# Queries and keys projected transposed, split in three bf16 pieces and stacked through scratch memory; the attention cut in ten packs with a new TensorE order

## The diff under test

The weights' columns are reordered so that one matrix product gives a half of the dimensions of 8 or 16 heads on 128 partitions with 256 tokens in the free direction; the keys are projected twice, with their halves swapped the second time. VectorE multiplies by cosine and sine (and adds the bias in the same instruction in the first layer), GpSimd adds, ScalarE and VectorE split the result in three bf16 pieces. The pieces are stored to scratch DRAM, and six transfers a group load the stack of 96 rows from there. The transposes, the copies out of PSUM and the bias products are gone. `q` and `k` now belong to the attention stage. There a pack is at most 512 columns wide (10 packs a group after 6 steps of up to 1024), units have four banks after three, scores three banks of one after two of two, there are six probability tiles of 512 after three of 1024, the values' product reads `v` directly, TensorE's order is given by two tables, and the loop over groups is written out.

```diff
-          "s_rest2", "s_low", "s_turn01", "s_take01", "s_turn23", "s_take23", "s_take_k"]
+A_HOPS = ["a_rstd", "a_apply", "a_turn", "a_high", "a_low", "p_q0a", "p_q0b", "p_q1a", "p_q1b", "p_ka", "p_kb", "p_va",
+          "p_vb", "r_hi", "r_lo", "r_mid", "r_end"]
...
+            psQ = [b.ps(f"psQ{n}", [P, 2, QUART]) for n in range(2)]
+            psV = b.ps("psV", [P, 2, P])
...
+            def keep(m):
+
+                quarter, u = m // 3, m % 3
+                at = slice(quarter * QUART, (quarter + 1) * QUART)
+                sp.wait_ge(s_low, m + 1)
+                for part, piece in enumerate(pieces[m % 3]):
+                    if u < 2:
+                        sp.dma_start(io["q_parts"][part, u, :, :, at].rearrange("f p t -> p f t"), piece[:]
+                                     ).then_inc(s_keep[m % 3], 16)
+                    else:
+                        sp.dma_start(io["k_parts"][part, :, at], piece[:, 0, :]).then_inc(s_keep[m % 3], 16)
+
+            def kept():
+                for n in range(3):
+                    sp.wait_ge(s_keep[n], 16 * PARTS * (NB // 2))
...
+            def rope_high(i, u):
+                if i % 2 == 0:
+                    return
+                m = 3 * (i // 2) + u
+                width = 2 if u < 2 else 1
+                act.wait_ge(s_turned, adds(m + 1))
+                if m >= 3:
+                    act.wait_ge(s_keep[m % 3], 16 * PARTS * (m // 3))
...
+            def rope_add(i, u):
+                if i % 2 == 0:
+                    return
+                m = 3 * (i // 2) + u
+                pool.wait_ge(s_rope, ropes(m + 1))
+                if m >= 3:
+                    pool.wait_ge(s_low, m - 2)
+                c, s_, out = t_cos[m % 2], t_sin[m % 2], turned[m % 3]
+                if u < 2:
+                    nc.gpsimd.tensor_tensor(out[:, 0, :], c[:, 0, :], s_[:, 1, :], ALU.subtract).then_inc(s_turned, 1)
+                    nc.gpsimd.tensor_tensor(out[:, 1, :], c[:, 1, :], s_[:, 0, :], ALU.add).then_inc(s_turned, 1)
+                else:
+                    nc.gpsimd.tensor_tensor(out[:, 0, :], c[:, 0, :], s_[:, 0, :], ALU.add).then_inc(s_turned, 1)
...
-            def a_rope(i):
-                dve.wait_ge(s_qkv, i + 1)
-                qk = psQ[:, 0:QW + KW].rearrange("p (h d) -> p h d", d=HD)
...
-            def take(i, u):
-                dve.wait_ge(s_stp, i * (QK_HEADS // 8) + u + 1)
-                if u < NH // 8:
-                    dst, src = attn["q"][0:STACK, 8 * u:8 * u + 8, i * P:(i + 1) * P], psS[u % 2][0:STACK, :, :]
-                else:
-                    dst, src = attn["k"][0:STACK, :, i * P:(i + 1) * P], psK[0:STACK, :, :]
-                nc.vector.tensor_copy(dst, src).then_inc(s_ste_dve, 1)
...
+            def rope(i, u):
+                if i % 2 == 0:
+                    return
+                quarter = i // 2
+                m = 3 * quarter + u
+                at = slice(quarter * QUART, (quarter + 1) * QUART)
+                dve.wait_ge(s_qk, m + 1)
+                if m >= 2:
+                    dve.wait_ge(s_turned, adds(m - 1))
+                out, c, s_ = psQ[m % 2], t_cos[m % 2], t_sin[m % 2]
+                if u == 2:
+                    for half, (dst, table) in enumerate(((c, cosk), (s_, sink))):
+                        if bias:
+                            nc.vector.scalar_tensor_tensor(out=dst[:, 0, :], in0=out[:, half, :],
+                                                           scalar=bqk[:, 4 + half:5 + half], in1=table[:, at],
+                                                           op0=ALU.add, op1=ALU.mult).then_inc(s_rope, 1)
+                        else:
+                            nc.vector.tensor_tensor(dst[:, 0, :], out[:, half, :], table[:, at], ALU.mult).then_inc(s_rope, 1)
+                    return
+                for dst, table in ((c, cos), (s_, sin)):
+                    if bias:
+                        for half in range(2):
+                            nc.vector.scalar_tensor_tensor(out=dst[:, half, :], in0=out[:, half, :],
+                                                           scalar=bqk[:, 2 * u + half:2 * u + half + 1],
+                                                           in1=table[:, at], op0=ALU.add,
+                                                           op1=ALU.mult).then_inc(s_rope, 1)
+                    else:
+                        nc.vector.tensor_tensor(dst[:], out[:], table[:, at].unsqueeze(1).to_broadcast([P, 2, QUART]),
+                                                ALU.mult).then_inc(s_rope, 1)
+
+            def rope_rest(i, u):
...
-            def turn_stack(i, u, out):
-                for j in range(8):
-                    last = nc.tensor.transpose(out[0:STACK, j, :],
-                                               stack[i % 2][:, 8 * u + j, :, :].rearrange("p s d -> p (s d)"),
-                                               identb[:])
-                last.then_inc(s_stp, 1)
...
+            def parts_of(i, u, half):
+                if i % 2 == 0:
+                    return
+                quarter = i // 2
+                m = 3 * quarter + u
+                if half == 0:
+                    if m == 0:
+                        pe.wait_ge(s_w_lo, len(splits))
+                    if u == 0:
+                        pe.wait_ge(s_n_lo, i + 1)
+                    if m >= 2:
+                        pe.wait_ge(s_rope, ropes(m - 1))
+                at = slice((2 * u + half) * P, (2 * u + half + 1) * P)
+                hi, lo = n_hi[quarter % 2], n_lo[quarter % 2]
+                for k in range(KC):
+                    for j, (wt, a) in enumerate(((wq_hi, hi), (wq_hi, lo), (wq_lo, hi))):
+                        last = nc.tensor.matmul(psQ[m % 2][:, half, :], wt[:, k, at], a[:, k, :],
+                                                start=(k == 0 and j == 0), stop=(k == KC - 1 and j == 2))
+                if half == 1:
+                    last.then_inc(s_qk, 1)
...
-STEPS = []
-for _c in range(S // 512):
-    _q0 = 512 * _c
-    for _kb in range(0, 4 * _c, 2):
-        STEPS.append((_c, [(_kb, _q0, 512, 0), (_kb + 1, _q0, 512, 512)]))
-    _d = 4 * _c
-    STEPS.append((_c, [(_d, _q0, 512, 0), (_d + 1, _q0 + 128, 384, 512), (_d + 3, _q0 + 384, 128, 896)]))
-    STEPS.append((_c, [(_d + 2, _q0 + 256, 256, 0)]))
-N_STEPS = len(STEPS)
...
-UNITS_WITH_STEP = [11, 7, 8, 9, 9, 4]
-TURN = 4
-AHEAD = sum(UNITS_WITH_STEP[TURN:])
-assert sum(UNITS_WITH_STEP) == N_UNITS and len(UNITS_WITH_STEP) == N_STEPS
-P_BUFS = 3
-assert N_STEPS % P_BUFS == 0
-U_BUFS = 3
...
+PACKS = [(0, [(0, 0, 512, 0)]), (0, [(3, 384, 128, 0), (1, 128, 384, 128)]), (0, [(2, 256, 256, 0)])]
+PACKS += [(1, [(kb, 512, 512, 0)]) for kb in range(5)]
+PACKS += [(1, [(7, 896, 128, 0), (5, 640, 384, 128)]), (1, [(6, 768, 256, 0)])]
+N_PACKS = len(PACKS)
+FIRST_HALF = 3
+DIAGONAL = [n for n, (c, tiles) in enumerate(PACKS) if tiles[0][0] >= 4 * c]
...
+UNITS_AFTER = [(1, 1, 1, 1), (2, 1, 1, 1), (1, 2, 1, 1), (1, 0, 1, 3), (0, 1, 2, 2), (1, 1, 1, 1), (2, 1, 1, 1),
+               (1, 1, 2, 0), (2, 1, 2, 1), (1, 1, 1, 2)]
+VALUES_AT = {(1, 0, 0): 2, (2, 0, 1): 1, (4, 2, 1): 2, (5, 2, 1): 2, (8, 0, 1): 2, (9, 1, 1): 1}
+LAG = 2
+TURN_AT = (8, 2, 0)
+AHEAD = 13
+BEFORE_TURN = AHEAD + sum(sum(row) for row in UNITS_AFTER[:TURN_AT[0]]) + sum(UNITS_AFTER[TURN_AT[0]][:TURN_AT[1]]) - N_UNITS
+assert sum(sum(row) for row in UNITS_AFTER) == N_UNITS and sum(VALUES_AT.values()) == N_PACKS and BEFORE_TURN >= 0
+P_BUFS = 6
+U_BUFS = 4
 assert N_UNITS % U_BUFS == 0
+E_BUFS = 3
...
-        psE = [b.ps(f"psE{n}", [P, 1024]) for n in range(2)]
...
+        psE = [b.ps(f"psE{n}", [P, 512]) for n in range(E_BUFS)]
...
-        def over_groups(eng, prologue, body):
-
-            prologue()
-            body(0)
-            with eng.Fori(1, NKV - 2) as g:
-                body(g)
-            body(NKV - 2)
-            body(NKV - 1)
...
+            def load(g):
+
+                c, h0 = g // 4, 4 * (g % 4)
+                row = 0
+                for part in range(PARTS):
+                    copies = PARTS - part
+                    q_rows = io["q_parts"][part, c].rearrange("f (d h) t -> (f d) h t", h=2 * NKV)[:, h0:h0 + REP, :]
+                    k_rows = io["k_parts"][0:copies].rearrange("a (r g) t -> r a g t", g=NKV)[:, :, g, :]
+                    into = slice(row, row + copies * HD)
+                    sp.dma_start(q[into, g * REP:(g + 1) * REP, :].rearrange("p h t -> p (h t)"),
+                                 q_rows.rearrange("r h t -> r (h t)").unsqueeze(1).to_broadcast([HD, copies, REP * S])
+                                 ).then_inc(s_stack[g], 16)
+                    sp.dma_start(k[into, g, :], k_rows).then_inc(s_stack[g], 16)
+                    row += copies * HD
...
+            for g in range(4):
+                load(g)
+            rows(0)
+            for g in range(NKV):
+                if g >= 1:
                     store(g - 1, 1)
```

(141 more changed lines are left out.)

457 lines of the change are left out of this document (184 added, 273 removed).

## The program it belongs to

```python
x = x + _layernorm(_L0_attn_ref(_layernorm(x, axis=-1), L0_attn_w_qkv, L0_attn_b_qkv, L0_attn_w_dense, L0_attn_b_dense), axis=-1)
x = x + _layernorm(_L0_ffn_ref(_layernorm(x, axis=-1), L0_ffn_router_weight, L0_ffn_router_bias, L0_ffn_expert_bias), axis=-1)
x = x + _layernorm(_L1_attn_ref(_layernorm(x, axis=-1), L1_attn_w_qkv, L1_attn_w_o), axis=-1)
x = x + _layernorm(_L1_ffn_ref(_layernorm(x, axis=-1), ...), axis=-1)

# one attention:
q, k, v = projections of x; q = _rope(q, cos, sin); k = _rope(k, cos, sin)
scores = jnp.einsum('bqhd,bkhd->bhqk', q, k) * SM_SCALE        # fp32, 4 query heads per key head
scores = jnp.where(mask, scores, -inf)
probs = jax.nn.softmax(scores, axis=-1)
ctx = jnp.einsum('bhqk,bkhd->bqhd', probs, v)
out = ctx @ w_dense
```

## Baseline

| what | before |
| --- | --- |
| time, median of 3 runs | 1425.49 us (1420.55 to 1428.0) |
| profiled execution, span | 1423.9 us |
| TensorE busy | 1120.6 us (79%) |
| VectorE busy | 848.4 us (60%) |
| ScalarE busy | 686.5 us (48%) |
| GpSimd busy | 356.2 us (25%) |

### Profiler output for the unedited kernel

One profiled execution on the slowest core, in us unless ns is written; L12 is line 12 of the kernel. 1 busy time (PEld: TensorE's weight loads), 2 busy tenths in 40 slices (PEclk: granted clock), 3 DMA queues, 4 the chain that ended last, 5 costly groups with the idle time before them and its releaser, 6 DMA issues. The chain is left out here.

```text
span 1423.9 us, 23822 instructions
## 1 busy us (share of the span) xinstructions
PE 1120.6 (79%) x7206; PEld 696.1 (49%) x7206; DVE 848.4 (60%) x1768; ACT 686.5 (48%) x1070; POOL 356.2 (25%) x542
## 2 busy tenths in 40 slices
PE   3887999999973789879999999635629999899940
PEld 2666333333321457653333333224529888888830
DVE  2454977777702577878777776035733656565636
ACT  3454065566561346642655655513314666566611
POOL 1020021111110343201111112114631344354423
PEclk9877599999996888876999999856759999999975
DMA  3000000000004200000000000033123677677644
GB/s 107 1 1 0 2 9 10 9 9 9 13 9 126 64 25 1 1 1 1 10 11 10 9 9 10 11 105 79 34 82 134 218 245 231 221 237 235 209 152 158
DMA packets 60180, 99.95 MB, mean 70 GB/s; under 512 B 18572, under 2 KB 36364, under 8 KB 56662
## 3 DMA queue, kind: packets, MB, share of 16 engines
q1 hardware_dynamic: 50774, 77.10, 17.5%
q0 software_dynamic: 9344, 22.07, 4.7%
HBM read 81.26 MB, written 22.71 MB: 73 GB/s over the span
## 5 line engine op out<-in xcount | busy, mean ns | idle before, releaser
L1001 DVE TENSOR_REDUCE b_mraw<-b_psU 128x1 f32<-128x512 f32 (+3 forms) x768 | 384.1, 551 | 115.3 <-PE b_psU L1027 69.2
L982 ACT ACTIVATE b_pt<-b_psE 128x1024 f32<-128x1024 f32 (+1 forms) x384 | 295.8, 813 | 211.8 <-PE b_psE L1044 210.3
L1024 PE MATMUL b_psU<-k,q 96*128 (+4 forms) x768 | 249.1, 361 | 14.5 <-PEq L56 3.6
L1044 PE MATMUL b_psE<-q,k 99*128 (+4 forms) x768 | 189.8, 334 | 23.0 <-ACT b_pt L982 17.5
L1064 PE MATMUL b_psO<-b_pt,b_vg 128*32 128x512 f32 (+3 forms) x1536 | 164.2, 515 | 15.0 <-ACT b_ob L972 11.0
L1024 PEld LDWEIGHTS b_psU<-k,q 96*128 (+1 forms) x768 | 76.7, 100 | 196.3 <-DVE b_mraw L1001 83.7
L1498 PE MATMUL m_psG<-m_x_hi,m_gu_hi 128*128 128x256 f32 x416 | 121.0, 291 | 0.0
L926 POOL TENSOR_SCALAR_AFFINE_SELECT b_pt<-b_pt 128x512 f32<-128x512 f32 (+1 forms) x96 | 74.4, 792 | 180.3 <-ACT b_pt L982 180.2
L1044 PEld LDWEIGHTS b_psE<-q,k 99*128 (+1 forms) x768 | 66.0, 99 | 108.3 <-ACT b_pt L982 43.1
L1498 PE MATMUL m_psG<-m_x_lo,m_gu_hi 128*128 128x256 f32 x416 | 118.9, 286 | 0.0
L1498 PE MATMUL m_psG<-m_x_hi,m_gu_lo 128*128 128x256 f32 x416 | 118.9, 286 | 0.0
(11 more groups left out here) (268 smaller groups left out, 2002.0 us busy)
## 6 DMA issues: line engine op xcount, KB each, us to landing
m_raw_gu<-in_gu SPq DMA_DIRECT2D x27, 1024.0 KB, 4.9
m_raw_dn<-in_dn SPq DMA_DIRECT2D x27, 512.0 KB, 4.2
ctx_scratch<-b_ob SPq DMA_DIRECT2D x128, 32.0 KB
c_inv<-rden_scratch SPq DMA_DIRECT2D x64, 64.0 KB
c_ctx_raw<-ctx_scratch SPq DMA_DIRECT2D x16, 256.0 KB, 3.8
x<-in_x SPq DMA_DIRECT2D x8, 256.0 KB, 4.6
den_scratch<-b_ob SPq DMA_DIRECT2D x128, 2.0 KB
c_w_raw<-in_wd SPq DMA_DIRECT2D x8, 256.0 KB, 3.3
```

What stands on the lines that cost most here:

```text
L982: nc.scalar.activation(pt[n % P_BUFS][:, j, 0:width], psE[u % 2][:, 0:width], ACT.Exp, scale=scale).then_inc(s_p, 1)
L1001: nc.vector.tensor_reduce(mraw[:, (u // len(UNITS)) * NB + qb, slot:slot + 1], psU[u % U_BUFS][:, 0:nk], AX.X, ALU.max).then_inc(s_max, 1)
L1024: last = nc.tensor.matmul(out[:, 0:nk], head(gm, j, qb * P, P), keys(gm, k0, nk), start=True, stop=not diagonal)
L1044: last = nc.tensor.matmul(psE[u % 2][:, col:col + w], keys(g, kb * P, P, STACK + MROWS), head(g, j, q0, w, STACK + MROWS), start=True, sto ...
```

## A guess before measuring

TensorE was taken to bound the attentions' steady part, with VectorE's maxima the floor after the change. The sum 2 x (20 + 8 + 27 - 12) = 86 us gave 1340 us, stated as 1345 us, range 1300 to 1395 us.

## On the chip

New time over old: 0.9079, so faster.

The changed kernel takes 1292.07 us (median of 4 runs, 1288.78 to 1297.2), the kernel before 1424.97 us (median of 4, 1420.55 to 1428.0): a ratio of 0.9079, 95% interval 0.9048 to 0.9111, or 133 us. The profiled execution is 137.5 us shorter.

| stage (us in the profiled executions) | before | after | difference |
| --- | --- | --- | --- |
| first projection, to the first unit | 141.7 | 101.0 | -40.7 |
| first attention, first unit to the last set of maxima | 252.2 | 218.6 | -33.6 |
| its end, to the reciprocal of the denominators | 46.5 | 39.1 | -7.4 |
| closing, mixture, second projection, to the first unit | 190.7 | 184.4 | -6.3 |
| second attention, first unit to the last set of maxima | 251.6 | 219.3 | -32.3 |

The account below looks back on a forecast made before the run.

Parts of the forecast that it names:

- the 29.5 us taken for a group of heads: Attention stages: a group of heads, at about 32 us in the trace, was forecast to take 29.5 us.
- the work saved in the first projection, 27 us: Projection stages: without transposes and their copies, 13 to 18 us a quarter against some 28, about 27 us saved a layer.
- The gain there must come from gaps; 29.5 us a group, about 20 us less a layer.: Attention stages: TensorE's products stay as they are, so only gaps shrink; 29.5 us a group, about 20 us less a layer.
- VectorE's floor of 26.5 us a group: Attention stages: VectorE's 48 maxima a group at 551 ns, 26.5 us, were taken as the floor of a group.
- Values kept away from the exponentials.: Attention stages: keeping values away from the exponentials was listed among the sources of gain from gaps, without its own size.
- No loop.: Attention stages: having no loop was listed among the sources of gain from gaps, without its own size.
- ScalarE pays for smaller packs, 22 us a group after 19.5.: Attention stages: exponentials at about 0.6 us per 512 columns make ScalarE's work 22 us a group after 19.5.
- Three banks give back 8 us of 45 behind the last maxima.: End of each attention, where TensorE waits for ScalarE: three score banks should give back 8 us of 45.
- The projections save 27 us a layer, less 12 for the round trip.: Projection stages: about 27 us saved a layer, less 12 us for storing the last pieces, waiting and loading the first group.
- The strongest way to the other side: TensorE's pace a group does not fall, projection keeps its slot-order pace at low clock: about 1445 us; chance of slower 0.08.

## Afterwards

### Why the prediction was wrong

The direction was right: 1345 us was forecast, with a range of 1300 to 1395 us, and 1292 us measured, below the range. Right too was that the gain in the attentions comes from gaps, with TensorE's products left as they are; the sum gave it too little. The step that failed is the 29.5 us taken for a group of heads, 20 us saved a layer: a group takes 28.2 us, and the attentions became 33.6 and 32.3 us shorter. The second term that was too small is the work saved in the first projection, 27 us: it was 56.

The main cause of the gain is that TensorE does the same products of the two attentions with less waiting between them, by a new order and three score banks for packs of 512 columns. The step between groups of heads fell from 33.0 to 28.2 us, 66 us over both stages, and the ends behind the last maxima by another 14 us, 80 of the 137.5 us between the profiled executions. In the changed kernel two score banks in place of three bring the step back to 32.05 us (1364.0 us in all), and the loss lies between units and scores; other places for the values' products, one pack behind in ten blocks in place of six, bring it back to 32.5 (1349.8 us), and there it lies at those blocks and where TensorE transposes the maxima. The old kernel with its loops written out, and nothing else changed, came only to 32.15 (1407.0 us). What the fourth unit bank and the narrow packs add by themselves is not shown.

Point by point:

- *The gain there must come from gaps; 29.5 us a group, about 20 us less a layer.* The mechanism was right, the size was not: 28.2 us and 33 us a layer. Two readings kept the term small. First, VectorE's floor of 26.5 us a group was 48 maxima times the mean length of a record, 551 ns; but records of neighbours overlap, and the maxima of the changed kernel fill 23.0 us a group (368.0 us over 16). The step stayed above even the wrong floor, but 3 us were put on top of it without a row behind them. The Trainium skill ("Perfetto Trace Analysis", section "Optimizing Scalar/DVE Operations") says that a profiled latency holds a part that overlaps with the next instruction; this trace agrees, by 548 ns on the mean against 479 ns of busy time for each of the 768 maxima. Second, TensorE's 19 of 20 us busy read as hardly any gap. Here are 160 us of the steady part before, then after, and two neighbours in the timeline before:

```profile
200.00:360.00 160.00, 150.77 (x1094) 58.59 (x1094) 118.71 (x239) 93.32 (x132) 29.21 (x55) 1.00 0.04 10
```

```profile
150.00:310.00 160.00, 154.50 (x1286) 72.50 (x1282) 132.38 (x280) 114.15 (x245) 34.99 (x66) 1.00 0.15 30
```

```profile
180.49 0.38 PE L1024 MATMUL b_psU<-k,q 96*128 96x512 bf16 x1
180.71 0.22 PE L1027 MATMUL b_psU<-mask,identb 128*128 128x128 bf16 x1
```

TensorE was busy 150.8 us before and 154.5 after, yet started 1094 products before and 1286 after. A record is longer than the pace (a product of 512 columns has 0.38 us and the next starts 0.22 us later), so that a pause of less than the difference leaves no idle time in the rows. The Trainium skill ("Trainium Kernel Development and Optimization", section "Best Practices") says to judge TensorE's distance to its roofline by the share of peak arithmetic and by the busy share of its weight loads, and not by that of its matmuls; the trace agrees as to the weight loads, which went from 58.6 to 72.5 us of those 160.
- *Values kept away from the exponentials.* The values' places did count, but not for that reason: with the values put one pack behind, TensorE waited less for exponentials than in the changed kernel. The lost time went to waits for the copy of the output and for GpSimd's split of the maxima, and to more switches between kinds of product.
- *No loop.* Worth 0.9 of the 4.8 us a step.
- *ScalarE pays for smaller packs, 22 us a group after 19.5.* It hardly did: the exponentials fill 19.2 us a group after 18.5 (307.8 and 295.8 us over 16 groups). The sum took mean lengths of records times their number, and again records of neighbours overlap.
- *Three banks give back 8 us of 45 behind the last maxima.* Right in size: 7.4 and 6.7 us, and with two banks the ends are 47.5 and 46.2 us again.
- *The projections save 27 us a layer, less 12 for the round trip.* The two together were not far off, 47 us against 30 over both layers, but that is luck, as the terms were wrong and partly cancel. The 12 us had no row behind them; the waits are 15.6 and 16.5 us. The first projection gained 40.7 us although 15.6 us of the round trip came on top, so its work became 56 us shorter. The sum had the transposes as the piece that goes; put back in the changed kernel, without their copies, they were worth 12.6 us. It left out the bias products, which the diff moves into VectorE's rotation: without them alone the old projection ended 28 us earlier. And it took the clock of the stage (about 0.75) as given, with 18 us a quarter; the quarters ran at full clock in about 15 us. If the two pieces may be added, though they were measured in different kernels, some 15 of the 56 us are left and not isolated: TensorE's pauses for the copies, which are gone too, and the low clock overlap with both. The second projection has no bias product; it gained about 23 us and gave 16.5 back. That the closing and the mixture in the same stage hold its pace is likely and was not tested.
- *The strongest way to the other side*, that TensorE's pace in a group is its own work and cannot fall, is refuted by the 28.2 us.

### What to carry to other kernels

Where TensorE looks 95% busy, count products over a window and compare it with the pace at which they start back to back; the difference is the room that an order or one more PSUM bank can win. Look at what a product waits for at its place in TensorE's queue, not only at how far it stands behind its producer: six blocks of values in place of ten, placed behind the copy of the output and where TensorE would else wait for the split of the maxima, and a third bank for the scores were each worth about 4 us of a step of 28.2, and each only with the other. Small fp32 products of one row, such as a bias, are not small: 32 of them were worth 28 us. The same addition inside VectorE's rotation took about 3 us of VectorE's busy time (the products with cosine and sine for the queries fill 13.9 us with the bias and 10.9 us in the second layer without it), beside TensorE's work.

### What the runs showed of the hardware that was not expected

Adding work made a stage shorter. In the old first projection TensorE paused for 1.5 to 2.3 us for copies, and the granted clock went to and fro between 1.0 and 0.5; with 384 added transposes in the pauses it held 1.0 from 60 to 120 us, the stage ended 6.8 us earlier, and the whole took 7.6 us less. A bias product of 512 columns and one row, 101 us into the kernel before, takes two records with 2.07 us together where the granted clock is 0.50, as long as four or five fp32r products of 128 rows and as many columns (one starts 0.43 us after the last there). In the changed kernel the clock stands at 0.50 in the window at the start of the attention, behind the 15.6 us without a product, where 72 products fill 18.54 of 20 us.
